# A Hadamard level moved from VectorE to TensorE, ternary weights moved in VectorE's order, down products moved in TensorE's order

## The chip, the cores and the metric

The kernel runs as one program on the 8 NeuronCores of one Trainium2 chip. Each core computes its own share of the tokens and waits for no other. The metric is device time in microseconds, of the slowest core. Lower is better. A core has five engines that take their instructions in program order, each from its own queue: TensorE (PE), VectorE (DVE), ScalarE (ACT), GpSimd (POOL) and SyncE (SP). They meet through semaphores.

## The reference

Six sublayers, each followed by a residual and a layer norm, on x of 4 x 256 x 256. The change lies in the third, a feed-forward layer whose activations are rotated by a Hadamard transform, rounded to 8 bits and multiplied by ternary weights:

```python
def act_quant(x):
    scale = 127.0 / jnp.clip(jnp.max(jnp.abs(x), axis=-1, keepdims=True), EPS)
    return jnp.clip(jnp.round(x * scale), -128.0, 127.0) / scale

def weight_quant(w):
    scale = jnp.clip(jnp.mean(jnp.abs(w)), EPS)
    return jnp.clip(jnp.round(w / scale), -1.0, 1.0) * scale

def h_bitlinear(x, w):
    return jnp.einsum('bsh,oh->bso', act_quant(fwht(x)), weight_quant(w))

gate = h_bitlinear(hidden_states, w_gate)      # 256 -> 1024
up = h_bitlinear(hidden_states, w_up)          # 256 -> 1024
return h_bitlinear(jax.nn.silu(gate) * up, w_down)   # 1024 -> 256
```

`fwht` over 1024 channels has ten levels of sums and differences. Behind this layer come a norm, causal attention, cross attention and a mixture of experts.

## The kernel before

A core works on two tiles of 128 tokens, a = 0 and a = 1. The feed-forward layer is part of `layer0`; its five functions `tensor`, `scalar`, `gpsimd`, `vector` and `sync` are the queues of the engines, written out by hand. Nothing reorders them.

The path of one tile through the layer's second half: the hidden activations (gate times up, 128 x 1024, fp32) are made by VectorE in two halves (`hidden`, L1020). Of the ten Hadamard levels, two are sums and differences on VectorE (sums) and GpSimd (differences), `butterflies`, L818. Then TensorE turns eight blocks of 128 columns (`turn_hidden`, L575), ScalarE copies them out of PSUM in two halves (`hidden`, L755), and TensorE multiplies them with the 128 x 128 Hadamard matrix (`rotate_hidden`), which is seven levels. The tenth level differs between the tiles:

- Tile 0 has it on TensorE: `rotate_hidden(0)` multiplies block j with [H, H] and block j + 4 with [H, -H], 256 columns each, and adds both in PSUM (L591, L592). Its output is in an order of its own, and `down(0)` reads the down weights in that order.
- Tile 1 has it on VectorE and GpSimd: `last_butterfly`, L823, two instructions on VectorE and one on GpSimd, and then multiplications of 128 columns (L584), half by half.

Then VectorE takes the maxima over both halves (`quantise_hidden`, L1030) and works out the scale in small operations (L1032 to L1035, L1039). The rounding is on ScalarE (`rounded_hidden`, L760), for tile 1's second half on VectorE (L1038). TensorE turns the rounded blocks (`turn_hidden_rounded`, L604). ScalarE takes the magic constant off again (`quantised_hidden`, L765), for tile 1's second half VectorE does (L1043). TensorE multiplies eight blocks with the down weights (`down`, L615, bf16). VectorE adds the residual (L1048), takes the statistics (L160, L163), GpSimd the root (L174, L175), and VectorE writes the normalised tile (`normalised`, L181).

The down weights are made ternary by VectorE in two halves (`ternary_down`, L1057 on tile TDT); `down` waits for both.

Two semaphores count the butterflies: `added` VectorE's and `subbed` GpSimd's. ScalarE's order behind the copies, which the change leaves as it is:

```python
rounded_hidden(0, 0)
rounded_hidden(0, 1)
quantised_hidden(0, 0)
rounded_hidden(1, 0)
quantised_hidden(0, 1)
quantised_hidden(1, 0)
```

`warm_up(M, bank, n)` issues n matmuls of 512 columns whose result nobody reads (L189); here they are called fillers.

The next layer's TensorE queue (`causal`) begins with eight transposes of the context (L1138), which ScalarE copies out in two instructions (L1315), and six fillers. Then come the transposes of the first normalised tile (`turn(0)`, L1147), which ScalarE copies (L1330), and the latents (L1153).

Of the kernel before, what the change touches and what calls it, by code (L numbers as in the profile page):

```python
# [16 lines left out]
P = 128  # L17
B, S, D = 4, 256, 256
# [31 lines left out]
ALU = mybir.AluOpType  # L50
# [64 lines left out]
def link(eng, tally, ins):  # L115

    eng.wait_ge(tally.sem, tally.inc(ins))
# [33 lines left out]
def bank(M, i, n=1):  # L151
    return M.PS[:, i:i + n, :].rearrange("p a b -> p (a b)")
# [33 lines left out]
def warm_up(M, at, n):  # L186

    for _ in range(n):
        M.nc.tensor.matmul(bank(M, at), M.WARM[:, 0:P], M.WARM[:, :], start=True, stop=True)  # L189
# [105 lines left out]
def layer0(M):  # L295
    nc, inp = M.nc, M.inp
# [3 lines left out]
    HF = FF // 2  # L300
    HJ = FJ // 2
# [42 lines left out]
    T, HA_, HB_, R2 = ([early_steps[:, (2 * k + a) * FF:(2 * k + a + 1) * FF] for a in range(TPS)] for k in range(4))  # L344
    HT = [PR[:, 4 * TPS + a, :, :, :].rearrange("p g i q -> p (g i) q") for a in range(TPS)]
    both = PR[:, 4 * TPS + 2, :, :, :].rearrange("p g i q -> p (g i q)").bitcast(BF16)
    Q2T = [both[:, a * FF:(a + 1) * FF].rearrange("p (j t) -> p j t", t=P) for a in range(TPS)]
# [19 lines left out]
    def xbank(a):  # L367
        return bank(M, 6 + a)

    def hbank(a, half):  # L370

        return bank(M, (0 if a else 4) + half)
# [18 lines left out]
    def tensor(pe):  # L391
# [23 lines left out]
        for k in range(2):  # L415
            last = nc.tensor.matmul(bank(M, 4)[0:DC, k * S:(k + 1) * S], CW[:, S + k * DC:S + (k + 1) * DC],  # L416
                                    CW[:, 0:S], start=True, stop=True)
# [4 lines left out]
        for i in range(TPS):  # L422
            last = nc.tensor.matmul(bank(M, 5)[:, i * S:(i + 1) * S], QG[:, 0, i * P:(i + 1) * P], QG[:, 1, :],
                                    start=True, stop=True)
# [82 lines left out]
        for i in range(TPS):  # L507
            for j in range(TPS):
                last = nc.tensor.transpose(bank(M, i)[:, j * P:(j + 1) * P],
                                           SIG[:, j, i * P:(i + 1) * P], M.IDF)  # L510
# [48 lines left out]
            last.then_inc(gu, 1)  # L559

        def turn_hidden(a):
            x = HB_[a] if a else HA_[a]
            if a:
                pe.wait_ge(hg, 4)
            else:
                pe.wait_ge(added, 4)
                pe.wait_ge(subbed, 4)
            for half in range(2):
                if a:
                    pe.wait_ge(added, 9 + half)  # L570
                if a and half:
                    pe.wait_ge(subbed, 9)
                for j in range(HJ):
                    at = (half * HJ + j) * P
                    last = nc.tensor.transpose(hbank(a, half)[:, j * P:(j + 1) * P], x[:, at:at + P], M.IDF)  # L575
                last.then_inc(hT, 1)

        def rotate_hidden(a):

            if a:  # L580
                for half in range(2):
                    pe.wait_ge(hT_sb, 2 * a + half + 1)
                    for j in range(HJ):
                        last = nc.tensor.matmul(hbank(a, half)[:, j * P:(j + 1) * P], HT[a][:, half * HJ + j, :], M.HAD[:, 0:P],  # L584
                                                start=True, stop=True)
                    last.then_inc(h2, 1)
                return
            pe.wait_ge(hT_sb, 2)
            for j in range(HJ):
                out = hbank(a, j // 2)[:, (j % 2) * S:(j % 2 + 1) * S]  # L590
                nc.tensor.matmul(out, HT[a][:, j, :], M.HAD[:, 0:2 * P], start=True, stop=False)  # L591
                last = nc.tensor.matmul(out, HT[a][:, HJ + j, :], M.HAD[:, P:3 * P], start=False, stop=True)  # L592
                if j % 2:
                    last.then_inc(h2, 1)

        def turn_hidden_rounded(a):
            for half in range(2):
                if a and half:
                    pe.wait_ge(r2_1, 1)
                else:  # L600
                    pe.wait_ge(r2_0, 2 * a + half + 1)
                for j in range(HJ):
                    at = (half * HJ + j) * P
                    last = nc.tensor.transpose(hbank(a, half)[:, j * P:(j + 1) * P], R2[a][:, at:at + P], M.IDF)  # L604
                last.then_inc(r2T, 1)

        def down(a):
            pe.wait_ge(tern_d, 2)
            for j in range(FJ):
                if j % HJ == 0:  # L610
                    if a and j:
                        pe.wait_ge(q2T_1, 1)
                    else:
                        pe.wait_ge(q2T_0, 2 * a + j // HJ + 1)
                last = nc.tensor.matmul(xbank(a)[:, 0:D], Q2T[a][:, j, :], M.TDT[:, j if a else j // 2 + HJ * (j % 2), :],  # L615
                                        start=j == 0, stop=j == FJ - 1)
            last.then_inc(dn, 1)

# [18 lines left out]
        rotate_hidden(0)  # L637
        turn_hidden(1)
        rotate_hidden(1)
        warm_up(M, 2, 2)  # L640
        turn_hidden_rounded(0)
        warm_up(M, 2, 5)
        turn_hidden_rounded(1)
        warm_up(M, 2, 1)
        down(0)
        down(1)

    def scalar(act):
# [168 lines left out]
        lo, hi = halves(src, half * HF, HF, h)  # L817
        nc_eng.tensor_tensor(halves(dst, half * HF, HF, h)[which], lo, hi, op).then_inc(done, 1)  # L818

    def last_butterfly(nc_eng, op, which, first, n, done):  # L820

        lo, hi = HA_[1][:, first:first + n], HA_[1][:, HF + first:HF + first + n]
        nc_eng.tensor_tensor(HB_[1][:, which * HF + first:which * HF + first + n], lo, hi, op).then_inc(done, 1)  # L823

    def gpsimd(pool):
        t = M.pool_chain

# [4 lines left out]
        for m in range(THIRD):  # L832
            units = slice(V_AT[m], V_AT[m] + len(range(m, UNITS, THIRD)))
            last = nc.gpsimd.memset(VM[:, :, units, :, at + m].rearrange("p k u i -> p k (u i)"), 1.0)
        last = nc.gpsimd.memset(VM[:, :, V_AT[1] + NCH - 1, :, at + THIRD - 1], 1.0)
# [54 lines left out]
        for a in range(TPS):  # L890
            for level in range(2):
                for half in range(2):
                    butterflies(pool, nc.gpsimd, ALU.subtract, 1, a, half, level, subbed)
        pool.wait_ge(added, 8)
        pool.wait_ge(subbed, 8)
        last_butterfly(nc.gpsimd, ALU.subtract, 1, HF // 2, HF // 2, subbed)

        pool.wait_ge(M.cleared, 6)
        pool.wait_ge(M.late_loaded, 16 * 8)
# [2 lines left out]
        for m in range(THIRD):  # L902
            nc.gpsimd.memset(M.VX[:, :, m::THIRD, THIRD * DX + m], 1.0)
            last = nc.gpsimd.tensor_copy(M.VX[:, :, m::THIRD, DX * m:DX * m + DX],
                                         M.CTX[:, :, :].rearrange("p k (h d) -> p k h d", d=DX)[:, :, m::THIRD, :])
# [16 lines left out]
    def vector(dve):  # L922
# [28 lines left out]
        done = [0] * TPS  # L951
# [74 lines left out]
        def quantise_hidden(a):  # L1026
            s = SC[a]
            for half in range(2):
                dve.wait_ge(h2, 2 * a + half + 1)
                last = nc.vector.tensor_reduce(s[:, 12 + half:13 + half], hbank(a, half), AX.X, ALU.max, apply_absolute_value=True)  # L1030
            link(dve, t, last)
            link(dve, t, nc.vector.tensor_tensor(s[:, 7:8], s[:, 12:13], s[:, 13:14], ALU.max))  # L1032
            link(dve, t, nc.vector.tensor_scalar(s[:, 8:9], s[:, 7:8], s[:, 6:7], EPS / 127, ALU.mult, ALU.max))
            link(dve, t, nc.vector.reciprocal(s[:, 9:10], s[:, 8:9]))
            nc.vector.tensor_scalar(s[:, 10:11], s[:, 9:10], s[:, 6:7], 127.0, ALU.mult, ALU.mult).then_inc(am2, 1)  # L1035
            if a:
                dve.wait_ge(am2, a + 1)
                nc.vector.tensor_scalar(R2[a][:, HF:FF], hbank(a, 1), s[:, 10:11], M.MAG, ALU.mult, ALU.add).then_inc(r2_1, 1)  # L1038
            link(dve, t, nc.vector.tensor_scalar(s[:, 11:12], s[:, 8:9], M.SW[:, 2:3], None, ALU.mult))  # L1039
# [6 lines left out]
        def residual(a):  # L1046
            dve.wait_ge(dn, a + 1)
            link(dve, t, nc.vector.scalar_tensor_tensor(Z[a][:, 0, :], xbank(a)[:, 0:D], SC[a][:, 11:12], M.XR[:, a, :],  # L1048
                                                        ALU.mult, ALU.add))
            norm_stats(M, dve, t, Z[a], [a], stats)  # L1050
# [4 lines left out]
        def ternary(k, out, view, signs, n, done):  # L1055
            dve.wait_ge(signs, n)
            nc.vector.scalar_tensor_tensor(out, view(RAW[k]), HALVES[:, k:k + 1], view(OVER[k]), ALU.is_gt, ALU.min).then_inc(done, 1)  # L1057
# [7 lines left out]
        def ternary_down(half):  # L1065
            ternary(2, M.TDT[:, half * HJ:(half + 1) * HJ, :].rearrange("p a b -> p (a b)"), rows(half), signs_down, half + 1, tern_d)
# [17 lines left out]
        sums(1, 0)  # L1084
        ternary_down(0)
        sums(1, 1)
        dve.wait_ge(added, 8)
        dve.wait_ge(subbed, 8)
        last_butterfly(nc.vector, ALU.add, 0, 0, HF, added)
        last_butterfly(nc.vector, ALU.subtract, 1, 0, HF // 2, added)  # L1090
        quantise_hidden(0)
        quantise_hidden(1)
        ternary_down(1)
        quantised_hidden(1)
        residual(0)
        normalised(0)
        residual(1)
        normalised(1)
# [717 lines left out]
```

## Time and profile before

| what | us |
|---|---|
| median of 3 runs | 141.42 (141.18 to 141.67) |
| the profiled execution | 141.92 |
| its span, first to last instruction, slowest core (core 4) | 140.2 |
| spans of the eight cores | 138.5 to 140.2 |
| mean granted clock of TensorE, of full speed | 0.992 to 1.000 |
| busy: TensorE / VectorE / ScalarE / GpSimd | 118.9 / 89.8 / 70.6 / 47.9 |

All profile times are microseconds from the start of the span of core 4. A row of the timeline gives start, duration, engine, line of the kernel, operation, destination and sources, shape, and how many instructions are merged into the row; in brackets stands how long the engine had been idle before and what ended this. PE is TensorE's matmuls, PEld its weight loads. A multiplication of fp32 by fp32 leaves two PE records. The shapes `128*128 128x256` are those of the weights and of the columns that stream through.

### The profile page before, as it was taken

To read this page: it belongs to the slowest core of one execution; us is meant where nothing else is said; L and a number is where in the kernel's file an instruction comes from. 1 tells how busy PE (TensorE), PEld (TensorE's weight loads), DVE (VectorE), ACT (ScalarE), POOL (GpSimd) and SP (SyncE) were. 2 spreads that over 40 slices of the span, in tenths; PEclk is the share of its full clock that TensorE was granted. 3 is DMA by queue.
4 is the path that set the end of the run, shared out by engine and by line. 5 is a ranking of instruction groups with operands and counts; after the bars stand their busy time and mean duration, and the time that the engine had idled before them with its cause. 6 is when DMAs were issued, how large, how long until landed. Compare 5 with 4: busy or idle time off the path is not lost.

```text
span 140.2 us, 2625 instructions; the slowest of 8 cores (138.5 to 140.2 us)
## 1 busy us (share of the span) xinstructions
PE 118.9 (85%) x1011; PEld 71.0 (51%) x1020; DVE 89.8 (64%) x229; ACT 70.6 (50%) x120; POOL 47.9 (34%) x94
## 2 busy tenths in 40 slices
PE   6998998898888586899999999787768889999950
PEld 2464544485446135675756757543535444444730
DVE  0039999986979699999550293346897602675431
ACT  3044999868887495068254314500566674124200
POOL 7044899952350467880251000008800000200001
PEclk9999999999999999999999999999999999999999
DMA  4999999998000000000000000000000000000001
GB/s 136 216 309 316 346 294 316 382 304 299 21 0 5 0 2 0 0 0 0 0 5 0 0 0 5 5 2 0 0 0 0 5 0 0 0 5 0 0 0 37
DMA packets 2972, 10.54 MB, mean 75 GB/s; under 512 B 592, under 2 KB 1168, under 8 KB 2320
## 3 DMA queue, kind: packets, MB, share of 16 engines
q1 hardware_dynamic: 2816, 9.85, 22.5%
q10 hardware_dynamic: 144, 0.52, 1.3%
q8 instruction: 8, 0.13, 0.4%
q14 instruction: 4, 0.03, 0.1%
HBM read 10.24 MB, written 0.13 MB: 74 GB/s over the span
## 4 chain that ended last, share of the span: by engine, by line
PE 49%; DVE 25%; ACT 11%; issue 9%; POOL 3%; POOLq 0%; another core or an unknown queue 0%; ACTq 0%; DVEq 0%
PE PS L1657 5%; PE PS L435 4%; PE PS L189 4%; PE PS L395 4%; PE PS L1672 3%; ACT STEPS L1550 3%; DVE x_NM L1576 2%; DVE STEPS L818 2%; PE PS L1487 2%; DVE TDT L1057 2%; ACT STEPS L678 2%; PE PS L407 2%; PE PS L400 2%; DVE ST L160 2%; POOL RS L175 2%
## 5 line engine op out<-in xcount | busy, mean ns | idle before, releaser
L189 PE MATMUL PS<-WARM 128*128 128x512 bf16 x68 | 17.6, 379 | 0.2
L678 ACT ACTIVATE STEPS<-PS,FRONT 128x1024 f32<-128x1024 f32 x12 | 13.0, 1114 | 2.8 <-PE PS L435 2.8
L174 POOL TENSOR_SCALAR e_RS<-e_AG 128x1 f32<-128x1 f32 x2 | 0.6, 304 | 34.0 <-DVE e_AG L163 34.0
L1576 DVE TENSOR_REDUCE x_NM<-PS 128x4 f32<-128x1024 f32 x8 | 9.6, 1220 | 1.8 <-PE PS L1477 1.8
L818 POOL TENSOR_TENSOR STEPS<-STEPS 128x256 f32<-128x256 f32 x8 | 8.3, 1052 | 7.2 <-DVE STEPS L1020 6.8
L189 PEld LDWEIGHTS PS<-WARM 128*128 128x128 bf16 x73 | 7.0, 99 | 6.0 <-issue 0.2
L1550 ACT ACTIVATE STEPS<-PS 128x512 f32<-128x512 f32 x16 | 8.6, 597 | 2.4 <-PE PS L1487 1.0
L853 POOL TENSOR_SCALAR_AFFINE_SELECT STEPS<-STEPS 128x1024 f32<-128x1024 f32 x8 | 8.6, 1092 | 2.1 <-ACT STEPS L678 2.1
L435 PE MATMUL PS<-QM,QK 32*128 32x512 f32 x48 | 6.8, 639 | 1.1 <-ACT STEPS L678 0.7
L1657 PE MATMUL PS<-GU,STEPS 128*128 128x512 f32 x16 | 7.4, 598 | 0.0
L174 POOL TENSOR_SCALAR c_RS<-c_AG 128x1 f32<-128x1 f32 x1 | 0.2, 222 | 20.8 <-DVE c_AG L163 20.8
L958 DVE MAX8 M<-TK 128x8 f32<-128x256 f32 x18 | 6.7, 417 | 0.0
L1487 PE MATMUL PS<-STEPS,KX 128*128 128x512 bf16 x13 | 4.3, 383 | 2.8 <-ACT STEPS L1550 1.1
L1374 DVE TENSOR_REDUCE NMP<-PS 128x4 f32<-128x1024 f32 x4 | 4.8, 1221 | 2.9 <-PE PS L1185 2.9
L962 DVE MATCH_REPLACE8 TK<-M,TK 128x256 f32<-128x256 f32 x16 | 6.5, 413 | 0.0
L395 PE MATMUL PS<-WARM 128*128 128x512 bf16 x12 | 5.3, 631 | 1.2 <-DVE WARM L924 1.2
L448 PE MATMUL PS<-STEPS,VM 128*32 128x128 f32 x192 | 6.3, 275 | 0.0
L448 PEld LDWEIGHTS PS<-STEPS,VM 128*32 128x32 f32 x192 | 4.9, 109 | 2.2 <-POOL STEPS L853 0.8
L926 DVE COPY QG<-PS 64x512 f32<-64x512 f32 x1 | 0.7, 682 | 8.1 <-PE PS L416 8.1
L1496 PE MATMUL PS<-STEPS,VX 128*32 128x128 f32 x128 | 5.6, 280 | 0.3
L818 DVE TENSOR_TENSOR STEPS<-STEPS 128x256 f32<-128x256 f32 x8 | 5.7, 761 | 0.0
L1542 ACT COPY STEPS<-PS 128x512 bf16<-128x512 bf16 x4 | 2.2, 587 | 6.4 <-PE PS L1468 6.3
(264 smaller groups left out, 282.1 us busy)
## 6 DMA issues: line engine op xcount, KB each, us to landing
GU<-in_GU SPq DMA_DIRECT2D x1, 2048.0 KB, 17.0
RAW<-in_gate SPq DMA_DIRECT2D x1, 1024.0 KB, 9.8
RAW<-in_up SPq DMA_DIRECT2D x1, 1024.0 KB, 13.0
RAW<-in_down SPq DMA_DIRECT2D x1, 1024.0 KB, 15.5
DN<-in_DN SPq DMA_DIRECT2D x1, 1024.0 KB, 17.8
CST<-in_const SPq DMA_DIRECT2D x1, 549.0 KB, 16.8
FRONT<-in_xq ACTq DMA_DIRECT2D x1, 512.0 KB, 4.3
FRONT<-in_Wvg SPq DMA_DIRECT2D x1, 512.0 KB, 7.1
```

Of the source, the lines that this page charges most:

```text
L189: M.nc.tensor.matmul(bank(M, at), M.WARM[:, 0:P], M.WARM[:, :], start=True, stop=True)
L395: nc.tensor.matmul(bank(M, 0), M.WARM[:, 0:P], M.WARM[:, :], start=True, stop=True)
L435: nc.tensor.matmul(bank(M, 2 * (s % 3) + g % 2), KT[rows, o, kt * P:(kt + 1) * P], QM[rows, :, o, qt * P:(qt + 1) * P], start=True, stop=T ...
L448: last = nc.tensor.matmul(bank(M, 6 + qt)[32 * i:32 * i + 32, chunk * P:(chunk + 1) * P], VM[:, kt, V_AT[m] + chunk, i, :], PR[:, s, g % 2 ...
L678: nc.scalar.activation(PR[:, s, :, :, :].rearrange("p g i q -> p (g i q)"), bank(M, 2 * (s % 3), 2), ACT.Exp, bias=bias, scale=0.125).then ...
L818: nc_eng.tensor_tensor(halves(dst, half * HF, HF, h)[which], lo, hi, op).then_inc(done, 1)
L853: nc.gpsimd.affine_select(out=v, in_=v, compare_op=ALU.is_ge, fill=0.0, base=0, pattern=[[0, 2 * I0], [1, P]], channel_multiplier=-1).then ...
L958: done[i] = t.inc(nc.vector.max(M8[:, i, :], TK[:, i, :] if k else SIM[:, i, :]))
L1487: nc.tensor.matmul(bank(M, second_bank(n, kt)), KX[:, half, j, kt * P:(kt + 1) * P], Q2[:, j, :, :].rearrange("p g q -> p (g q)"), start=T ...
L1550: nc.scalar.activation(PR[n % 3][:, kt, :, :].rearrange("p g q -> p (g q)"), bank(M, second_bank(n, kt)), ACT.Exp, scale=DX ** -0.5).then_ ...
L1576: nc.vector.tensor_reduce(NM[:, n // 2 * 2 * GX + n % 2:(n // 2 + 1) * 2 * GX:2], bank(M, 2 * (n % 2), 2).rearrange("p (g k) -> p g k", g=GX),
L1657: last = nc.tensor.matmul(bank(M, 2 + b), XT[:, c, :], M.GU[:, c, 4 * FI * b:4 * FI * (b + 1)], start=c == 0, stop=c == CH - 1)
```

## The change

- Tile 1's last Hadamard level goes to TensorE in the form of tile 0's; the three L823 and `last_butterfly` go, and with them the half-by-half form of `rotate_hidden(1)` and the second order of the down weights in `down(1)`.
- VectorE makes the second half of the down weights between `quantise_hidden(0)` and `quantise_hidden(1)`, where it was behind both.
- On VectorE `residual(0)` goes ahead of `quantised_hidden(1)`.
- On TensorE `down(0)` goes ahead of `turn_hidden_rounded(1)`; the fillers 2, 5 and 1 around these steps become one group of 3 between `down(0)` and `turn_hidden_rounded(1)`.

```diff
         def turn_hidden(a):
-            x = HB_[a] if a else HA_[a]
-            if a:
-                pe.wait_ge(hg, 4)
-            else:
-                pe.wait_ge(added, 4)
-                pe.wait_ge(subbed, 4)
+            x = HA_[a]
+            pe.wait_ge(added, 4 * a + 4)
+            pe.wait_ge(subbed, 4 * a + 4)
             for half in range(2):
-                if a:
-                    pe.wait_ge(added, 9 + half)
-                if a and half:
-                    pe.wait_ge(subbed, 9)
                 for j in range(HJ):
...
         def rotate_hidden(a):
 
-            if a:
-                for half in range(2):
-                    pe.wait_ge(hT_sb, 2 * a + half + 1)
-                    for j in range(HJ):
-                        last = nc.tensor.matmul(hbank(a, half)[:, j * P:(j + 1) * P], HT[a][:, half * HJ + j, :], M.HAD[:, 0:P],
-                                                start=True, stop=True)
-                    last.then_inc(h2, 1)
-                return
-            pe.wait_ge(hT_sb, 2)
+            pe.wait_ge(hT_sb, 2 * a + 2)
             for j in range(HJ):
...
-                last = nc.tensor.matmul(xbank(a)[:, 0:D], Q2T[a][:, j, :], M.TDT[:, j if a else j // 2 + HJ * (j % 2), :],
+                last = nc.tensor.matmul(xbank(a)[:, 0:D], Q2T[a][:, j, :], M.TDT[:, j // 2 + HJ * (j % 2), :],
                                         start=j == 0, stop=j == FJ - 1)
...
         rotate_hidden(1)
-        warm_up(M, 2, 2)
         turn_hidden_rounded(0)
-        warm_up(M, 2, 5)
+        down(0)
+        warm_up(M, 2, 3)
         turn_hidden_rounded(1)
-        warm_up(M, 2, 1)
-        down(0)
         down(1)
...
-        pool.wait_ge(added, 8)
-        pool.wait_ge(subbed, 8)
-        last_butterfly(nc.gpsimd, ALU.subtract, 1, HF // 2, HF // 2, subbed)
...
         sums(1, 1)
-        dve.wait_ge(added, 8)
-        dve.wait_ge(subbed, 8)
-        last_butterfly(nc.vector, ALU.add, 0, 0, HF, added)
-        last_butterfly(nc.vector, ALU.subtract, 1, 0, HF // 2, added)
         quantise_hidden(0)
+        ternary_down(1)
         quantise_hidden(1)
-        ternary_down(1)
+        residual(0)
         quantised_hidden(1)
-        residual(0)
         normalised(0)
```

## Rows read from the trace of the kernel before

**Rows 1.** Chain of waits, 58 to 76 us, core 4: start us, us, what ran.

```profile
58.35 1.56 DVE STEPS L823 x2
...
69.93 0.43 DVE X L181
70.49 0.41 PE PS L1147 x2
```

**Rows 2.** Timeline, VectorE, GpSimd, ScalarE, 55 to 62 us, up to tile 0's rounding.

```profile
55.37 1.74 DVE L1057 SCALAR_TENSOR_TENSOR TDT<-RAW,HALVES,QK 128x1024 bf16<-128x1024 f32 x1
57.04 1.28 DVE L818 TENSOR_TENSOR STEPS<-STEPS 128x256 f32<-128x256 f32 x2
58.40 1.23 POOL L823 TENSOR_TENSOR STEPS<-STEPS 128x256 f32<-128x256 f32 x1 [0.70 <-DVE STEPS L818]
59.83 1.27 DVE L1030 TENSOR_REDUCE f_SC<-PS 128x1 f32<-128x512 f32 x2
62.03 1.45 ACT L760 ACTIVATE STEPS<-PS,CST,f_SC 128x512 f32<-128x512 f32 x2 [0.79 <-DVE f_SC L1035]
```

**Rows 3.** Timeline, TensorE: tile 0's transposes, its rotation's first and last rows (8).

```profile
52.95 1.09 PE L575 MATMUL PS<-FRONT,STEPS 128*128 128x128 f32 x8 [0.78 <-DVE STEPS L818]
54.77 0.70 PE L591 MATMUL PS<-CST,STEPS 128*128 128x256 f32 x2 [0.73 <-ACT STEPS L755]
...
57.90 0.59 PE L592 MATMUL PS<-CST,STEPS 128*128 128x256 f32 x2
```

**Rows 4.** Timeline, TensorE: tile 1's transposes and rotation.

```profile
59.19 1.43 PE L575 MATMUL PS<-FRONT,STEPS 128*128 128x128 f32 x8 [0.69 <-DVE STEPS L823]
60.50 2.05 PE L584 MATMUL PS<-CST,STEPS 128*128 128x128 f32 x16
```

**Rows 5.** Timeline, 62 to 67.3 us: from tile 1's maxima to the down products.

```profile
62.15 1.29 DVE L1030 TENSOR_REDUCE f_SC<-PS 128x1 f32<-128x512 f32 x2
...
64.02 1.24 PE L189 MATMUL PS<-WARM 128*128 128x512 bf16 x5
64.37 0.78 ACT L760 ACTIVATE STEPS<-PS,CST,f_SC 128x512 f32<-128x512 f32 x1 [0.21 <-DVE f_SC L1035]
65.04 0.59 ACT L765 ACTIVATE STEPS<-PS 128x512 bf16<-128x512 f32 x1
65.20 1.09 PE L604 MATMUL PS<-FRONT,STEPS 128*128 128x128 f32 x8
65.33 1.29 DVE L1057 SCALAR_TENSOR_TENSOR TDT<-RAW,HALVES,QK 128x1024 bf16<-128x1024 f32 x1
66.54 0.68 DVE L1043 TENSOR_SCALAR STEPS<-PS 128x512 bf16<-128x512 f32 x1
```

**Rows 6.** Timeline, 66.6 to 75 us: down products, next layer's context, first tile.

```profile
66.68 1.92 PE L615 MATMUL PS<-TDT,STEPS 128*128 128x256 bf16 x16 [0.17 <-DVE TDT L1057]
67.76 0.48 DVE L1048 SCALAR_TENSOR_TENSOR STEPS<-PS,f_SC,XR 128x256 f32<-128x256 f32 x1 [0.54 <-PE PS L615]
68.44 0.61 PE L1138 MATMUL PS<-IDB,CS 128*128 128x128 bf16 x8
69.08 2.04 ACT L1315 COPY KX<-PS 64x1024 bf16<-64x1024 bf16 x2 [2.60 <-PE PS L1138]
71.14 0.37 ACT L1330 COPY RAW<-PS 128x256 f32<-128x256 f32 x1
73.82 0.44 PE L1147 MATMUL PS<-FRONT,X 128*128 128x128 f32 x2
```

**Rows 7.** Page, part 5: the costliest groups, here the first fillers of the kernel.

```profile
L395 PE MATMUL PS<-WARM 128*128 128x512 bf16 x12 | 5.3, 631 | 1.2 <-DVE WARM L924 1.2
```

**Rows 8.** Windows (stretch, length, busy us and count by engine, clock, DMA share, GB/s).

```profile
40.00:50.00 10.00, 7.54 (x37) 3.96 (x36) 8.32 (x20) 6.97 (x13) 2.74 (x4) 1.00 0.01 2
...
75.00:90.00 15.00, 14.40 (x205) 10.60 (x209) 6.79 (x10) 5.49 (x14) 0.00 (x0) 1.00 0.00 1
```

**Rows 9.** Timeline, TensorE, 40 to 50 us: the row behind its longest hole.

```profile
47.18 0.61 PE L558 MATMUL PS<-TUT,FRONT 128*128 128x512 bf16 x2 [0.91 <-DVE TUT L1057]
```

More of the change, by code:

```diff
@@ L818, in butterflies @@
         nc_eng.tensor_tensor(halves(dst, half * HF, HF, h)[which], lo, hi, op).then_inc(done, 1)
-    def last_butterfly(nc_eng, op, which, first, n, done):
-        lo, hi = HA_[1][:, first:first + n], HA_[1][:, HF + first:HF + first + n]
-        nc_eng.tensor_tensor(HB_[1][:, which * HF + first:which * HF + first + n], lo, hi, op).then_inc(done, 1)
     def gpsimd(pool):
```

## Prediction

> **What bounds the kernel now.** I read four views in this order. The page says that TensorE is busy 85% of the span, but an average names no limit for one stage. So I took the chain of waits between 58 and 76 us, where the change works [rows 1]. The reader is to see there that VectorE carries the chain from 58.35 to 66.6 us: the two L823 (last Hadamard level of the second tile), four maxima L1030, their small operations, the ternary weights L1057. Then TensorE's sixteen down products, the first tile's residual and norm, and the first transposes of the next layer, L1147 at 70.49. Third, the timeline engine by engine, for the durations and for who stands in whose queue [rows 2 to 6]. Last, the page's list of groups and the windows, for the clock and for slack further down [rows 7 to 9].
>
> Two things in [rows 6] count beyond the chain. Behind the last down product (matmul start 68.33: 66.68 + 1.92 - 0.27) TensorE's queue holds eight transposes L1138 (first at 68.44) and six filler products, and only then L1147. And ScalarE's two copies L1315, which need L1138, run from 69.08 to 71.12; the copy of the first tile, L1330, starts at 71.14, right behind them, though its transposes ended at 70.90. So L1330 follows the last down product at 71.14 - 68.33 = 2.81 us, whenever tile 0 is normalised. The chain names the norm (L181), which ends at 70.36; TensorE and ScalarE are level with it. I call the start of the last down product T. It is the number that decides.
>
> **The parts, one by one.** All times are of the profiled core 4.
>
> Removed: two L823 of VectorE (58.35, 1.56 us) and one of GpSimd (1.23 us). The second tile's butterflies of the level before end on VectorE at 57.04 + 1.28 = 58.32 [rows 2]. The new wait of TensorE is for these. TensorE finishes the first tile's rotation at the same moment (last record starts at 58.11, ends at 58.49) [rows 3], so the eight transposes L575 start at about 58.38 instead of 59.19: a gain of 0.81.
>
> Added: the second tile's rotation takes the first tile's form, 16 records of 256 columns in place of 16 of 128. What stands before it is as for tile 0: transposes at 52.95, rotation at 54.77, thus 1.82 later, so it starts at 60.20. (The form before could start on its first half alone, 60.50 - 59.19 = 1.31 behind its transposes, so that only 0.30 is left of the 0.81.) It lasts as L591/L592 do, from 54.77 to 58.49 = 3.72 us, against 2.05 for L584 [rows 3, 4]. It ends at 63.92. Its first half is ready at about 62.1. In the kernel before the end was 60.50 + 2.05 = 62.55. The part alone is thus late by 1.37.
>
> VectorE. With L823 gone the maxima of tile 0 start at 58.35 instead of 59.83 (-1.48) [rows 2]; the second half's sums are there at 58.49, before the first maximum is done. The scale that ScalarE waits for comes at 60.55 instead of 62.03. The second half of the down weights, 1.29 us [rows 5], now lies from 60.67 to 61.96, in time that VectorE would spend waiting for the first maximum of tile 1 (62.1). I cost it at nothing; left on the chain it would be the 1.3 us that it is now. Even at the 1.74 that the first half took beside GpSimd's butterflies [rows 2] it ends at 62.4 and only the first of the two maxima moves, while the second waits for 63.92 anyway. The second maximum runs 63.97 to 64.65. From there to the rounding is as before (maxima end at 62.15 + 1.29 = 63.44, rounding at 64.37, so 0.93) [rows 5]: the second tile is rounded from 65.58 on, instead of 64.37, by ScalarE and VectorE both. So far +1.21.
>
> TensorE's new order. The transposes L604 of tile 0 are ready to go at 62.0 but stand behind the rotation: 63.8 to 64.9. ScalarE's order is not changed: first half of tile 0 (L765), then the rounding L760 of tile 1, and only then L765 of tile 0's second half. The first runs from 64.5 to 65.1, then ScalarE waits for the scale of tile 1 until 65.58, and the second L765 starts 0.67 behind it (64.37 to 65.04 in the row) [rows 5], at 66.25, and ends at 66.84. The first tile's down products now stand ahead of everything else of tile 1. Their first four go at 65.1, their last four wait until 66.89, and the last of the eight starts at 67.22 (0.11 each: 15 steps in 66.68 to 68.33). The residual of tile 0 starts at 67.54 against 67.76 (-0.22). Queued behind this wait on TensorE are three filler products (3 x 0.215, from five in 1.24 us: (1.24 - 0.38) / 4) [rows 5] and the transposes of tile 1, whose input has been ready since 66.4. They start at 67.97 instead of 65.20. This is the turned wait: down(0) early in the program is late in time, since its input hangs on ScalarE's order, and it holds tile 1 for 1.6 us.
>
> Then the tail: the eight transposes end 1.09 later [rows 5], at 69.06; VectorE's L1043 takes 0.68 [rows 5], 69.10 to 69.78; the last four down products start at 69.84 and T = 69.84 + 3 x 0.11 = 70.17. Against 68.33 this is **+1.84 us**. VectorE's queue does no harm: the residual and statistics of tile 0 are done at 68.70, the root comes at about 69.7, and the norm L181 starts at 69.8 behind L1043, against 69.93.
>
> Behind T everything is queued as before: L1138, six fillers, L1147 not before 72.0 (68.44, some 0.44 for the eight transposes and 6 x 0.215 make 70.17, and 1.84 more), ScalarE's copies until 72.96, L1330 at 70.17 + 2.81 = 72.98 against 71.14 (+1.84). Tile 1's residual can start at 70.5, about where it did, but its transposes stood at 73.82 behind TensorE's work on tile 0 [rows 6], so that this costs nothing. GpSimd's context work behind its L823 can start at 57.70 (58.40 - 0.70) instead of 59.63, and TensorE reads it only in L1138. From 75 to 90 us TensorE is busy 14.40 of 15.00 us [rows 8] with work that all follows from L1330. I see nothing there that starts on a clock of its own, so the shift goes to the end: no absorption in the sum, and 0.4 at most, by the 0.60 idle in that window, for the range.
>
> The removed fillers (eight to three in this stretch, those before the first two groups of transposes and before the products) cost nothing as time: they lay in waits. Their cover is the clock, below.
>
> Sum: -0.30 (the rotation starts) + 1.67 (it lasts 3.72 for 2.05) - 0.16 (the maxima end 0.73 behind it, where VectorE's queue made it 0.89) = +1.21 at the rounding; + 1.56 for tile 1's transposes held behind down(0) (67.97 - 65.20 - 1.21); - 0.93, which is given back behind them: VectorE's L1043 no longer waits for the weights, and only four products are left of the sixteen ((70.17 - 67.97) against (68.33 - 65.20)). Total +1.84. The profiled execution took 141.92 with a span of 140.2, so 1.7 lie around the span, unchanged. It would become 143.8 with a span of 142.0. The median of the runs, 141.42, becomes 141.42 + 1.84 = 143.26; I give 143.2.
>
> **The rivals.** *The norm rules, no slowdown.* The chain of waits names L181 as what L1147 waited for [rows 1, 6]. In the new order L181 starts 0.1 earlier. If the last down product, L1138 and the copies did not stand ahead of L1147 and L1330, or had over 1.8 us of slack in their queues, the time would be 141.42 - 0.1 = 141.3. It decides from the point at which T + 2.81 falls below L181's new end, 70.2, plus 0.8 (70.36 to 71.14), that is, from T below 68.2. For it speaks the name in the chain. Against it, that the copies of [rows 6] end 0.02 before L1330 begins.
>
> *The order costs less.* If L765 of tile 0's second half ran in ScalarE's hole, from 65.1 to 65.7, down(0)'s last four would start at 65.74, the last at 66.07, and with three fillers behind it tile 1's transposes at 66.82 instead of 67.97: 1.15 less, so +0.69 and 142.1. For it: its input is there at 64.9. Against: ScalarE takes its instructions in program order, as in [rows 5], where L765 at 65.04 follows L760 at 64.37, though what it reads was there before the fillers of 64.02.
>
> *The clock falls.* TensorE now stands idle from 65.6 to 66.9, 1.2 us, and five fillers are gone. If the clock went from 2.4 to 1.2 GHz behind that hole, the products and transposes up to 71 would take twice as long. The only stretch of slow products here is the beginning: twelve fillers in 5.3 us [rows 7], where twelve at 0.215 are 2.6. So 2.7 more: 141.42 + 1.84 + 2.7 = 146.0. Against it: from 40 to 50 us TensorE is idle for 2.46 of 10 us [rows 8], in holes of up to 0.91 [rows 9], and the granted clock is 1.00. The Trainium skill, "TensorE: Matmul & The Clock Gate", in its section on why this matters for your kernels, speaks against such holes: too long a pause between bursts of products puts the clock back to the lower level. [...]
>
> **How the numbers follow.** Forecast (+1.84, in the order above) 0.80; the order costs less 0.07; the norm rules or a gain 0.09; the clock falls 0.04. A measurement of this kernel can tell about 0.3% (0.4 us) from no change. Slower by more than that: 0.80 + 0.04 and most of the 0.07, 0.90. Same: 0.07. Faster: 0.03. The range: the estimate of T adds some ten waits, each good to about 0.05, so 0.3 either way; absorption by 0.4 downwards; median against median 0.3. Low is 142.4, high is 144.1, which leaves out the two lower rivals and the clock.
>
> **What would show it.** In the changed kernel: rotation L591/L592 of tile 1 from 60.2 to 63.9; weights L1057 at 60.7; L765 of tile 0's second half at 66.25, behind an L760 at 65.6; a hole on TensorE until 66.9; tile 1's transposes at 68.0; last down product near 70.2 and ScalarE's copies L1315 from 70.9; L1330 at 73.0. I am wrong if the last down product starts before 69, or if L1330 starts more than 0.3 ahead of the end of L1315, or if the next layers, from L1330 on, take more than 0.4 us less than before.

## The result and the profile after

| | before | after |
|---|---|---|
| median, us | 141.54 (141.18 to 141.81, 4 runs) | 143.34 (143.22 to 143.87, 4 runs) |
| ratio, 95% interval | | 1.0133 (1.0102 to 1.0164) |
| profiled execution, us | 141.92 | 143.87 |
| span of its slowest core | 140.2 (core 4) | 142.1 (core 3) |
| span of core 4 | 140.2 | 141.2 |

The change makes the kernel 1.8 us slower. The forecast was 143.2, between 142.4 and 144.1. All medians and ratios here leave out the executions in a slower state, which the kernel before falls into as well.

The edit moves the line numbers. Of the lines that are read below, before and after: transposes L575, now L568; rotation L591 and L592, now L576 and L577; maxima L1030, now L1005; down weights L1057, now L1032; rounding L760, now L743; the magic constant off, L765 and L1043, now L748 and L1018; transposes of the rounded blocks L604, now L589; down products L615, now L600; residual L1048, now L1023; context transposes L1138, now L1109, and their copies L1315, now L1286; transposes of the first normalised tile L1147, now L1118, and its copy L1330, now L1301. The table further down keeps the numbers of before, as the prediction does, and each run has numbers of its own, a few lines off.

The cores reach the changed stretch at slightly different times, so I compare distances from a common mark: the end of VectorE's butterflies (L818 before, L801 after). To the start T of the last down product it is 10.01 or 10.02 us on all eight cores before (58.32 to 68.33 on core 4), and 11.82 to 11.84 on five cores after. The other three (3, 5 and 7) have 12.34 to 12.39, which is told below. To the copy of the first tile into the next layer (L1330, now L1301) it is 12.83 before and 14.65 after: +1.82. From that copy to the end of the span it is 68.1 to 68.5 us on all cores of both kernels, except on cores 4 and 5 before (69.1). So all of the change's price arises between the butterflies and L1301, and nothing behind gives any of it back.

The timeline of the changed kernel, core 4, TensorE. These rows answer to [rows 3 to 6]; the butterflies end at 58.10 here, 0.22 earlier than in the rows of before.

```profile
58.16 1.09 PE L568 MATMUL PS<-FRONT,STEPS 128*128 128x128 f32 x8
59.98 0.70 PE L576 MATMUL PS<-CST,STEPS 128*128 128x256 f32 x2 [0.73 <-ACT STEPS L738]
...
63.10 0.59 PE L577 MATMUL PS<-CST,STEPS 128*128 128x256 f32 x2
63.53 1.04 PE L589 MATMUL PS<-FRONT,STEPS 128*128 128x128 f32 x8
64.91 0.60 PE L600 MATMUL PS<-TDT,STEPS 128*128 128x256 bf16 x4 [0.34 <-ACT STEPS L748]
66.67 0.61 PE L600 MATMUL PS<-TDT,STEPS 128*128 128x256 bf16 x4 [1.16 <-ACT STEPS L748]
67.33 0.59 PE L189 MATMUL PS<-WARM 128*128 128x512 bf16 x2
67.76 1.04 PE L589 MATMUL PS<-FRONT,STEPS 128*128 128x128 f32 x8
69.14 1.06 PE L600 MATMUL PS<-TDT,STEPS 128*128 128x256 bf16 x8 [0.34 <-ACT STEPS L748]
70.03 0.61 PE L1109 MATMUL PS<-IDB,CS 128*128 128x128 bf16 x8
70.48 1.46 PE L189 MATMUL PS<-WARM 128*128 128x512 bf16 x6
71.78 0.38 PE L1118 MATMUL PS<-FRONT,X 128*128 128x128 f32 x2
```

The reader is to see the first tile's products in two groups, with 1.16 us of idle TensorE between them, and the second tile's transposes L589 only after them. VectorE and ScalarE of the same core and kernel, which answer to [rows 2, 5, 6]:

```profile
58.02 1.27 DVE L1005 TENSOR_REDUCE f_SC<-PS 128x1 f32<-128x512 f32 x2
60.46 1.32 DVE L1032 SCALAR_TENSOR_TENSOR TDT<-RAW,HALVES,QK 128x1024 bf16<-128x1024 f32 x1
62.01 0.69 DVE L1005 TENSOR_REDUCE f_SC<-PS 128x1 f32<-128x512 f32 x1 [0.23 <-PE PS L577]
63.73 0.69 DVE L1005 TENSOR_REDUCE f_SC<-PS 128x1 f32<-128x512 f32 x1 [1.03 <-PE PS L577]
...
67.39 0.48 DVE L1023 SCALAR_TENSOR_TENSOR STEPS<-PS,f_SC,XR 128x256 f32<-128x256 f32 x1 [1.11 <-PE PS L600]
68.84 0.69 DVE L1018 TENSOR_SCALAR STEPS<-PS 128x512 bf16<-128x512 f32 x1 [0.29 <-PE PS L589]
69.55 0.41 DVE L181 TENSOR_SCALAR X<-STEPS,AG,RS 128x256 f32<-128x256 f32 x1
...
64.17 0.60 ACT L748 ACTIVATE STEPS<-PS 128x512 bf16<-128x512 f32 x1 [2.39 <-PE PS L589]
65.35 0.78 ACT L743 ACTIVATE STEPS<-PS,CST,f_SC 128x512 f32<-128x512 f32 x1 [0.58 <-DVE f_SC L1010]
66.03 0.59 ACT L748 ACTIVATE STEPS<-PS 128x512 bf16<-128x512 f32 x1
70.68 2.04 ACT L1286 COPY KX<-PS 64x1024 bf16<-64x1024 bf16 x2 [1.68 <-PE PS L1109]
72.74 0.37 ACT L1301 COPY RAW<-PS 128x256 f32<-128x256 f32 x1
```

The weights (L1032) do hide: VectorE still waits 0.23 us for the first maximum behind them. The first tile's norm is written by 69.96, and yet its copy starts at 72.74. The chain of waits of this core says why. It no longer passes through the norm:

```profile
63.73 0.70 DVE f_SC L1005
...
65.35 0.78 ACT STEPS L743
66.12 0.50 ACT STEPS L748
66.67 0.61 PE PS L600 x4
67.33 0.59 PE PS L189 x2
67.92 0.45 PE PS L589 x4
68.40 0.61 ACT STEPS L748
69.14 1.06 PE PS L600 x8
70.20 0.46 PE PS L1109 x8
70.68 1.01 ACT KX L1286
71.71 1.01 ACT KX L1286
72.74 0.38 ACT RAW L1301
```

### The profile page after: what moved, and what is told of

The parts are those of the page before. It is cut to its first block, busy times and chain, and to the rows that moved or that the text cites. A ratio compares the mean times of both kernels' runs of the same rounds, so it can differ in the third digit from the quotient of the medians.

```text
span 142.1 us, 2618 instructions; the slowest of 8 cores (140.4 to 142.1 us)
## 1 busy us (share of the span) xinstructions
PE 120.8 (85%) x1015; PEld 71.6 (50%) x1015; DVE 88.8 (63%) x227; ACT 70.6 (50%) x120; POOL 46.8 (33%) x93
## 4 chain that ended last, share of the span: by engine, by line
PE 57%; ACT 15%; DVE 13%; issue 6%; DMA 4%; POOL 3%; POOLq 0%; ACTq 0%; DVEq 0%
PE PS L1628 5%; PE PS L189 4%; DMA FRONT<-in_xq 4%; PE PS L435 4%; PE PS L1458 3%; PE PS L576 3%; PE PS L1643 2%; PE PS L577 2%; PE PS L1448 2%; PE PS L400 2%; ACT STEPS L661 2%; PE PS L407 2%; ACT STEPS L1521 2%; DVE TUT L1032 2%; ACT STEPS L1528 2%
## 5 line engine op out<-in xcount | busy, mean ns | idle before, releaser
L189 PE MATMUL PS<-WARM 128*128 128x512 bf16 x68 | 17.1, 379 | 0.0
L801 POOL TENSOR_TENSOR STEPS<-STEPS 128x256 f32<-128x256 f32 x8 | 8.3, 1051 | 7.2 <-DVE STEPS L995 6.8
L1458 PE MATMUL PS<-STEPS,KX 128*128 128x512 bf16 x16 | 5.1, 383 | 1.9 <-ACT STEPS L1528 0.7
L576 PE MATMUL PS<-CST,STEPS 128*128 128x256 f32 x16 | 5.0, 392 | 1.5 <-ACT STEPS L738 1.5
L395 PE MATMUL PS<-WARM 128*128 128x512 bf16 x12 | 4.8, 586 | 1.2 <-DVE WARM L899 1.2
L801 DVE TENSOR_TENSOR STEPS<-STEPS 128x256 f32<-128x256 f32 x8 | 5.7, 764 | 0.0
```

Of the source, the lines that this page charges most:

```text
L1458: nc.tensor.matmul(bank(M, second_bank(n, kt)), KX[:, half, j, kt * P:(kt + 1) * P], Q2[:, j, :, :].rearrange("p g q -> p (g q)"), start=T ...
```

## The experiments

"Before" stands for the kernel before, run on the same chip beside them (medians 141.44, 141.38 and 141.46). Distances are from the butterflies' end to T and to the first tile's copy, on the cores whose granted clock stayed at 1.00 up to the copy, unless said otherwise.

### The three pieces, alone and undone

**rotation_alone**: only the last level is moved.

```diff
         rotate_hidden(1)
+        warm_up(M, 2, 2)
         turn_hidden_rounded(0)
-        down(0)
-        warm_up(M, 2, 3)
+        warm_up(M, 2, 5)
         turn_hidden_rounded(1)
+        warm_up(M, 2, 1)
+        down(0)
         down(1)
...
         quantise_hidden(0)
-        ternary_down(1)
         quantise_hidden(1)
-        residual(0)
+        ternary_down(1)
         quantised_hidden(1)
+        residual(0)
```

> Only the first part of the change: tile 1's last Hadamard level on TensorE, all three orders (TensorE, VectorE, fillers) as before. Theory A (the start T of the last down product sets the end, and T is found by following each queue): tile 1 is rounded 1.21 us later, at 65.58; its transposes follow at once, 66.41; the second half of the down weights, behind the maxima again, runs 66.5 to 67.8 and the sixteen products start behind it at 67.88. T = 69.5 against 68.33: +1.2 us, 142.7. Rival B (the longer rotation is the whole cost and the orders are free): +1.7 to +1.8, 143.3, as the whole change. Rival C (the first tile's norm sets the end): it starts 1.2 later here, +1.2, so this run does not tell A from C.

Measured: 142.56, ratio 1.0075 (1.0051 to 1.0099); T at 11.21 to 11.22, which is 1.20 later than before. So the longer rotation costs 1.2 by itself and not 1.7: of what it lost, it won 0.3 by starting earlier, and the rest at the maxima, which follow it more closely, as in the forecast.

**order_undone**: the changed kernel with TensorE's order and fillers of before and L1018 ahead of the residual; the weights stay between the maxima.

```diff
         quantise_hidden(0)
         ternary_down(1)
         quantise_hidden(1)
-        residual(0)
         quantised_hidden(1)
+        residual(0)
```

(TensorE as in the diff above.)

> The changed kernel with TensorE's order and fillers of before (both groups of transposes, then both groups of products) and the residual of tile 0 behind tile 1's L1018 again; the down weights stay between the maxima. Theory A: tile 1's transposes start at 66.41 instead of 67.97, L1018 ends at 68.2, the sixteen products start at 67.5, T = 69.15: +0.8 against before, 142.4, and 1.0 less than the changed kernel. Rival B (the rotation is the whole cost): no change against the changed kernel, +1.8. Rival C (the norm sets the end): the residual of tile 0 comes 1 us later than in the changed kernel (68.6 against 67.54) and the time rises by that, to 144.3.

Measured: 142.3, ratio 1.0061 (1.0042 to 1.0079); T at 10.86 to 10.88, 0.85 behind before. It differs from rotation_alone only in where the weights stand, and T is 0.34 us earlier: that is what the weights' new place is worth. The early products, with the fillers around them and the residual's place, therefore cost the changed kernel 11.83 - 10.87 = 0.96. This run does not decide on the rival by which the norm sets the end. Its 144.3 was reckoned from the changed kernel's 143.3, which that rival does not explain. From before, it gives what was measured too: the first tile's norm ends 12.87 us behind the butterflies, where before has 12.02, so it is 0.85 late, as T is. The next run tells them apart.

**scalar_swapped**: two instructions of ScalarE change places.

```diff
-        rounded_hidden(1, 0)
         quantised_hidden(0, 1)
+        rounded_hidden(1, 0)
```

> The changed kernel with two instructions of ScalarE swapped: tile 0's second half is taken off the magic constant (L748) before tile 1 is rounded (L743). Theory A: the L748 runs in ScalarE's hole, 65.1 to 65.7, the hole on TensorE before the last four products of tile 0 shrinks from 1.16 us to almost nothing, tile 1's transposes start at 66.8 instead of 67.97: T = 69.0, +0.7 against before, 142.2. Rival B: no change, 143.3. Rival C (the norm sets the end): the residual of tile 0 would start 1.1 earlier, and the time would fall below before's, 140.4.

Measured: 142.03, ratio 1.0038 (1.0022 to 1.0054); T at 10.48 to 10.50 on seven cores, 0.48 behind before, where I had 0.7. The hole is gone altogether; TensorE, ScalarE and the norm on core 0 (butterflies end at 58.62):

```profile
65.44 1.03 PE L600 MATMUL PS<-TDT,STEPS 128*128 128x256 bf16 x8 [0.34 <-ACT STEPS L748]
66.52 0.59 PE L189 MATMUL PS<-WARM 128*128 128x512 bf16 x2
66.95 1.04 PE L589 MATMUL PS<-FRONT,STEPS 128*128 128x128 f32 x8
...
64.69 1.08 ACT L748 ACTIVATE STEPS<-PS 128x512 bf16<-128x512 f32 x2 [2.39 <-PE PS L589]
...
69.01 0.41 DVE L181 TENSOR_SCALAR X<-STEPS,AG,RS 128x256 f32<-128x256 f32 x1 [0.29 <-POOL RS L175]
71.93 0.37 ACT L1301 COPY RAW<-PS 128x256 f32<-128x256 f32 x1
```

Two L748 back to back take 1.08 and not 1.2, so all eight products run without a pause; that is most of the 0.2 that I missed. So 1.34 us of T (11.83 - 10.49) hang on this one line of ScalarE, which the change does not touch; with it the early products are 0.38 better than the late ones of order_undone, without it 0.96 worse. And this run puts the norm out as what sets the end: it is done at 69.42, 10.80 behind the butterflies and 1.22 earlier than before, and yet the copy comes at 71.93, 13.31 behind them and 0.48 later than before. That rival had 140.4.

**orders_alone**: the kernel before with the changed orders; the last level stays on VectorE and GpSimd. Its diff is that of the change without `turn_hidden`, `rotate_hidden`, `down` and `last_butterfly`.

> The kernel before with the change's orders alone (down weights between the maxima, tile 0's products early, three fillers, residual of tile 0 ahead), tile 1's last level still on VectorE and GpSimd. Theory A: the maxima of tile 1 end 1.3 later behind the weights, tile 1 is rounded at 65.67, nearly as in the changed kernel, and from there all is as in it: T = 70.3, +1.9, 143.4. So the rotation adds nothing to the orders, though it costs 1.2 by itself. Rival B: the orders are free, 141.5.

Measured: 144.49, ratio 1.0207 (1.0182 to 1.0231): some 3 us slower than before, 1.1 more than forecast. The order up to the hole is as expected (L758 at 65.57, the last four products at 66.89). What is new lies behind the hole. Windows of core 0 (columns as in [rows 8]), then its TensorE:

```profile
64.00:68.00 4.00, 1.85 (x12) 1.06 (x12) 2.72 (x9) 1.43 (x3) 0.00 (x0) 0.98 0.00 0
68.00:72.00 4.00, 4.00 (x26) 3.02 (x25) 2.05 (x6) 0.60 (x1) 0.79 (x2) 0.59 0.00 0
```

```profile
66.89 0.61 PE L615 MATMUL PS<-TDT,STEPS 128*128 128x256 bf16 x4 [1.98 <-ACT STEPS L763]
67.55 0.74 PE L189 MATMUL PS<-WARM 128*128 128x512 bf16 x2
68.09 1.91 PE L604 MATMUL PS<-FRONT,STEPS 128*128 128x128 f32 x8
69.92 1.69 PE L615 MATMUL PS<-TDT,STEPS 128*128 128x256 bf16 x8
```

The clock falls to its lower level on all eight cores between 64 and 72 us; eight transposes take 1.91 us instead of 1.09, eight products 1.69 instead of 1.06. T is at 12.82 to 13.49.

**orders_filled**: the same with seven fillers in the hole.

```diff
             for j in range(FJ):
+                if j == HJ and not a:
+                    warm_up(M, 2, 7)
                 if j % HJ == 0:
```

> The kernel of the run with the orders alone and seven fillers (1.5 us) in the hole of 1.98 us that TensorE has between the first and the last four products of tile 0. In that run the granted clock fell on all eight cores behind the hole, between 64 and 72 us. If the hole made the clock fall and the fall is what the forecast of that run lacked: the clock stays at 1.00 there, the last down product starts 11.9 us behind the butterflies' end instead of 13.0 to 13.5, and the time is 143.4, 1.1 less. If the fall has another cause (fewer fillers altogether, the order): no change, 144.5.

Measured: 143.16, ratio 1.0104 (1.0069 to 1.0139); the clock stays at 1.00 on all eight cores, T at 11.81 to 11.83. That is the changed kernel's value to 0.02. So the missing 1.1 of the run before was the clock. It also shows that, with the orders as changed, it makes no difference who does the last level: two of VectorE's L821 and GpSimd's one (as [rows 1, 2] for L823), or 1.67 us more of TensorE. Tile 1 is rounded 7.25 us behind the butterflies in both (64.81 - 57.56 on core 0 here, 65.35 - 58.10 in the changed kernel). Whether the seven fillers had to lie in the hole, or would have kept the clock from beside it as well, was not tried.

### The queue behind the last product

**context_early**: the context work of GpSimd stands ahead of its butterflies, its transposes ahead of the first tile's rotation, its copies behind that tile's copies.

```diff
         turn_hidden(0)
+        pe.wait_ge(hg, 4)
+        M.turn_context(pe)
         rotate_hidden(0)
...
         hidden(0)
+        M.copy_context(act)
         hidden(1)
```

(`turn_context` and `copy_context` hold the moved lines of `causal`.)

> The changed kernel; GpSimd's context work stands ahead of its butterflies (in its idle time from 42.3 to 46.0), TensorE's eight context transposes between tile 0's transposes and rotation (a hole of 0.73 us), ScalarE's two copies of them behind tile 0's copies (idle for 4.4 us there). The six fillers stay. Nothing stands between the last down product and the next layer but these. Theory A (the tail behind T is a queue of 2.81 us: transposes, fillers, copies): T stays at +1.84, the first tile is read T + 1.40, and L1330's like starts at 72.0 instead of 73.0: 1.0 less than the changed kernel, 142.4. If the first tile's norm sets the end: no change, 143.3.

Measured: 142.49, ratio 1.0088 (1.0068 to 1.0109); T at 11.82 to 11.83 as in the changed kernel, the first tile's copy at 13.65 instead of 14.65. Of the 1.00, 0.46 is TensorE's eight context transposes (the first tile's transposes now start 1.40 behind T, where they had 1.86), and the rest is what ScalarE's copies added behind TensorE's queue.

**context_early_bare**: the same without the six fillers.

```diff
-        warm_up(M, 5, 6)
         pe.wait_ge(M.late_loaded, 16 * 8)
```

> The same without the six fillers. Theory A: the first tile's transposes stand right behind the last down product, which ends level with tile 0's norm (70.2); the copy starts at about 71.0, 2.0 us earlier than in the changed kernel: 141.4, no slower than the kernel before. If the fillers only lay in a wait: as the run with them.

Measured: 141.2, ratio 0.999 (0.9977 to 1.0003): T is still at 11.82, as late as in the changed kernel, and the kernel is as fast as before. The copy is at 12.46. The whole 1.8 us thus passed through the queue behind the last product: 2.19 us of it (14.65 - 12.46) can be taken out, 1.19 of them with the six fillers.

**before_context_early**: the same two edits on the kernel before.

> The kernel before with the same move of the context and without the six fillers. Its first tile's transposes waited for the norm, and its copy stood 0.2 us behind ScalarE's context copies. Theory A: 0.2 less, 141.3; the tail was almost free there, so that the same move that gives 2.0 to the changed kernel gives next to nothing here. If the queue behind the products cost both kernels alike: 2.0 less, 139.5.

Measured: 141.25, ratio 1.0011 (0.9978 to 1.0043), with times from 140.84 to 142.94, which is too wide to show 0.2 us; the distance shows it, the copy at 12.62 instead of 12.83. The queue that costs the changed kernel 2.19 us cost the kernel before 0.21, since it lay beside the wait for the norm:

```profile
70.18 0.41 PE L1161 MATMUL PS<-FRONT,X 128*128 128x128 f32 x2 [1.89 <-DVE X L181]
```

**all_early**: context early, no six fillers, ScalarE's swap, and no three fillers behind tile 0's products.

> The changed kernel with the context moved, without the six fillers, with the two instructions of ScalarE swapped and without the three fillers behind tile 0's products. Theory A: tile 1's transposes start at 66.5, T = 68.7, the first tile's norm ends at 68.9 and its copy starts at 69.7 against 71.14 in the kernel before: 1.4 less than before, 140.1. If the clock needs the nine fillers: slow products after 66 and a time above before's.

Measured: 139.99, ratio 0.9911 (0.9889 to 0.9933), the fastest of all: 1.4 us faster than before. The copy is at 11.38, 1.44 earlier. The three orders and the move of the last level, which made the kernel slower, are all in it. How the 1.4 us divide between ScalarE's swap, the three fillers and the orders no run tells alone, and the swap was not tried on the kernel before. TensorE on core 4:

```profile
65.55 1.03 PE L600 MATMUL PS<-TDT,STEPS 128*128 128x256 bf16 x8 [0.34 <-ACT STEPS L749]
66.82 1.09 PE L589 MATMUL PS<-FRONT,STEPS 128*128 128x128 f32 x8 [0.24 <-ACT STEPS L744]
68.25 1.11 PE L600 MATMUL PS<-TDT,STEPS 128*128 128x256 bf16 x8 [0.34 <-ACT STEPS L749]
69.68 0.41 PE L1131 MATMUL PS<-FRONT,X 128*128 128x128 f32 x2 [0.32 <-DVE X L181]
```

**products_late**: as context_early_bare, with the products of tile 0 behind both groups of transposes, L1018 ahead of the residual, and no fillers in the stretch.

> The changed kernel with the context moved early, without the six fillers, and with TensorE's and VectorE's order of before (both groups of transposes, then all sixteen products, L1018 ahead of tile 0's residual), weights between the maxima, no fillers in the stretch. The last down product starts at about 68.6, level with the fastest run so far (68.7). Theory A, with the tail's queue gone: the first tile's norm now sets the end, since its products start at 67.3 and its residual stands behind L1018: residual 68.45, norm ends at 71.0, copy at 71.8 against 71.14 before, so 142.1, 2 us more than the run with tile 0's products early. If the start of the last down product set the end here too: 140.0.

Measured: 142.02, ratio 1.0034 (1.0013 to 1.0055). T is at 10.65, which is 1.2 earlier than in context_early_bare, and yet the kernel is 0.8 slower: its copy is at 13.25. TensorE of core 0 waits for the norm:

```profile
67.27 1.91 PE L600 MATMUL PS<-TDT,STEPS 128*128 128x256 bf16 x16
71.07 0.41 PE L1131 MATMUL PS<-FRONT,X 128*128 128x128 f32 x2 [1.89 <-DVE X L181]
```

My expectation put T at 68.6; with sixteen products from 67.3 on the last one starts later, at 67.3 + 15 x 0.11 = 68.95, and 58.32 + 10.65 = 68.97 is that. The time followed from the norm, and fits: the norm was to end at 71.0, and 58.32 + 12.66 = 70.98.

## Why the prediction was right

By its own steps, with measured values moved by the 0.22 us by which core 4 is early:

| step | forecast | measured |
|---|---|---|
| tile 1's transposes start | 58.38 | 58.38 |
| its rotation starts | 60.20 | 60.20 |
| second half of the weights | 60.67 to 61.96 | 60.68 to 62.00 |
| tile 1 is rounded | 65.58 | 65.57 |
| second L765 of tile 0 | 66.25 | 66.25 |
| last four products of tile 0 | 66.89 | 66.89 |
| tile 1's transposes L604 | 67.97 | 67.98 |
| T | 70.17 | 70.15 |
| first tile's copy | 72.98 | 72.96 |

The mechanism is borne out piece by piece. The rotation alone moved T by 1.20, where the forecast had 1.21 at the rounding. The orders' share, +1.56 and -0.93, is the rest, 0.63. The runs split it otherwise: -0.34 for the weights' place and +0.96 for the early products. The claim that decided the sign was that L1330 follows the last product by 2.81 us and not the norm: it held, 2.81 or 2.82 on every core after, and context_early_bare, which breaks it, gives the whole loss back.

*The norm rules* was wrong for this kernel: the norm ended at 69.96, TensorE read it at 71.78 and the copy stood at 72.74. It is right in another surrounding: with the queue out of the way, in products_late, the norm sets the end and T does not. There and in before_context_early the copy starts 0.60 behind the norm's end (13.25 - 12.66, 12.62 - 12.02); the prediction's condition for this rival had 0.8, which in the kernel before held 0.21 of the queue.

*The order costs less* needed the swap that only scalar_swapped made: forecast 142.1, measured 142.03.

*The clock falls* did not come true behind the hole of 1.16 us; the granted clock of the changed kernel was 1.00 there on all eight cores. The Trainium skill, "TensorE: Matmul & The Clock Gate", on why this matters for your kernels, warns of idle gaps between bursts of products that are longer than any hole in this stretch; by it alone no fall was to come behind 1.16 us, and none came. In orders_alone the clock fell behind 1.98 us, which is shorter than the page's gaps too: there page and trace differ, and the measurement decides. My price for the fall, 2.7 us from the start of the kernel, was too high for this place: 1.0 to 1.7 in T (12.82 to 13.49 against 11.82).

Some of the text was off. The last step to T came out by luck. The prediction let the last four products of tile 1 wait for VectorE's L1043. The chain above does not pass there: it goes from ScalarE's L748 for tile 1's first half, done at 69.01, into all eight products, which run from 69.14 without a pause. VectorE's L1018 ends at 69.53, just before the fifth of them, and both paths give the same T within a few hundredths.

The range does not follow from its own terms either. They add up to 1.0 downwards and 0.6 upwards, and it was put at 0.8 below and 0.9 above.

The agreement of the profiled execution (forecast 143.8 with a span of 142.0, measured 143.87 with 142.1) is partly chance. The span of 140.2 that I started from held a fall of the clock late in the kernel on core 4. Its stretch from the first copy to the end was 0.9 us longer than that of core 0, and 0.6 of this was there right behind the fall, at 135.2. The row is in the windows of the kernel before:

```profile
128.00:134.00 6.00, 6.00 (x25) 4.05 (x24) 2.19 (x7) 1.84 (x5) 0.00 (x0) 0.92 0.00 0
```

The slowest core after had another one, at about 50 us. And the prediction did not see that VectorE's last level had also covered a late rotation of tile 0, which the last section shows.

## What to carry to other kernels

Follow the queue of each engine past the stretch that is edited: the work behind it (here eight transposes, six fillers and two copies of the next layer) is free only as long as something else is waited for, and turns into path as soon as the edit eats that wait. Where one engine's instructions are put forward, look up in what order the other engines deliver their inputs; an early place in one queue is a late one if the supplier's order stays. Before fillers are added or a stage is reordered, clear the tail first: the whole change was worth +1.8 us with the tail in place, nothing that the times can show without it (141.2 against 141.25 in before_context_early), and -1.4 when one supplier's order was mended and three fillers dropped as well. The early products alone, up to their fillers and the residual's place, cost 1.0 us with the tail (143.34 against 142.3 in order_undone) and won 0.8 without it (141.2 against 142.02 in products_late).

## What was not expected of the hardware

*A hole's length alone did not tell whether the clock falls.* Behind 1.98 us in orders_alone it fell on eight of eight cores. In products_late TensorE has holes of 1.61 and 1.89 us, in before_context_early one of 1.89, and the granted clock stayed at 1.00 on all eight cores of both. What apart from the length tells them apart was not tried.

*A fall ahead of the change.* On three of eight cores of the changed kernel the clock fell between 48 and 56 us, where the instructions are those of the kernel before. Core 3, TensorE; on core 4 the same rows took 0.59 to 0.61:

```profile
49.89 1.03 PE L554 MATMUL PS<-TGT,FRONT 128*128 128x512 bf16 x2
50.71 1.06 PE L558 MATMUL PS<-TUT,FRONT 128*128 128x512 bf16 x2
```

It came and went from run to run: on 2 cores of rotation_alone, 1 each of scalar_swapped, context_early_bare and all_early, 2 of orders_alone, none of the others. Where the last level is on TensorE it costs 0.5 to 0.6 us (11.78 instead of 11.21 in rotation_alone), since the rotation of tile 0 ends late and that of tile 1 stands right behind it. In orders_alone, where VectorE's last level lies between, the transposes of tile 0's rounded blocks (L604) stand 4.54 behind the butterflies with such a fall (core 1) and 4.55 without (core 0): it is covered. In the stretch of the fall the instructions of orders_alone are those of the kernel before, so that it can meet the fall too. Whether it does as often can't be told from 16 profiled cores that show none (before and before_context_early).
